# A fused attention and mixture-of-experts kernel: eight shared tiles inside the attention's tail, sends before the barrier, weights split step by step

## The chip, the core and the metric

One core of one Trainium2 chip. The metric is the device time of one launch in microseconds (us), median over runs. Engines: PE (TensorE, matmuls and transposes), DVE (VectorE), ACT (ScalarE), POOL (GpSimd), SP (SyncE, issues most DMAs). Each engine works its own instructions in order; semaphores tie them together.

## The reference

2048 tokens of width 256, one block of attention and one of experts, both gated by a modulation vector:

```python
h = layernorm(x) * (1 + ca) + sa
x = x + ga * attention(h)          # 16 heads of 16, a window of 64 keys, chunks of 64 tokens
h = layernorm(x) * (1 + cb) + sb
w, idx = router(h)                 # scores |u * silu(g)|, softmax over 16 experts, top 4 of probs + bias
y = sum_e coeff[:, e] * (silu(h @ Wg[e].T) * (h @ Wu[e].T)) @ Wd[e].T     # experts, inner width 176
z = (silu(h @ Sg.T) * (h @ Su.T)) @ Sd.T                                  # shared expert, inner width 352
x = x + gb * (y + z)
```

## The kernel before

Tokens are worked in 16 tiles of 128. Three blocks follow each other, with a barrier of all engines between them: `project_qkv`, `attention_and_routing` and `experts_and_output`. Matmuls are done in float32 pieces: each operand is split into a high part (copied by ACT to the type float32r) and a low part (raw minus high, by DVE or POOL), and `three` (L104, its matmuls are L108) does three products for each 128 rows of contraction. So each weight has to be split once, and each activation tile too.

`attention_and_routing` is written out tile by tile (`each_tile`). For tile n each engine has a `tile` function: scores for the row maxima (SB), scores transposed (TB, with the maxima fed back as a row of MM by an SP DMA, `put_max`, L670), exponentials on ACT (`exps`, L780), weighing of the values (`weigh`, L1171), output projection, residual sum x1 and second layernorm; h2 of a pair of tiles comes from POOL (`modulate`, L840 and L846). A pair then goes through router (PE, 32 columns), scores, softmax and choice (DVE: `route_scores`, `route_probs`, `route_choice`), ranks within each expert (a matmul with a triangle), and `place`. POOL's `send_rows` (L143) writes each token's row with four indirect DMAs a tile (eight a pair, each 1 KB of h2 and 128 bytes of weights and ids a row) to its slots in `xs_scr`, a table in HBM ordered by expert. x1 and h2 are also stored to HBM by token (`x1_scr`, `h2_scr`). SP loads the raw weights of experts 0 to 7 in tiles 0 to 3 (L720, L721); ACT issues the loads of experts 8 to 14 after the last tile (L159, L160).

After the last tile comes the tail: the last two pairs' routing, then `steps_table` on DVE, a chain of 20 small ops that makes of the counts by expert the list of steps (which 128 rows of `xs_scr`, which expert), two small matmuls and a copy (L1071). `fill_up` (L153) pads each expert's rows to full steps.

`experts_and_output` begins, on POOL, with the last pair's eight sends. SP loads the shared weights and expert 15, fills up the other 12 experts, waits for all sends and only then loads the rows of steps 0 to 3 (L1410). ACT and DVE first split 14 of 16 experts' weights (L1485, L1486, L1638, L1644; POOL the low parts of the down weights of experts 6 to 15, L1548) and the shared ones, then begin on x; PE waits in steps 0 to 2 for one expert each and in step 3 for all. The 80 steps run in `for_steps`: four, three rounds of a loop of 24, four. A step s on PE: gate-up of s (GU), transposes of x of s+2 (XT), down of s-2 (YP), transposes of the activations of s-1 (HT). ACT does silu, high parts and picks coefficients and ids; DVE the gating, low parts, and `y_gate`; POOL sends the 128 rows of results with an indirect DMA to `ys_scr` (L1566), four rows a token.

Then 16 tiles of the shared expert run through the same pipeline (`shared_gate_up`, `shared_down`), reading h2 by `load_h2` (L1400). Meanwhile SP loads x1 (`load_add`, L1432, 2 MB) and the routed results (`load_planes`, L1436, eight loads of 1 MB, two tiles each). POOL adds up four planes and x1 for tiles 2 to 15 (L1582); tiles 0 and 1 are `KEPT`: DVE adds their shared result to x1 first and folds their planes in `add_kept` (L1629, L1631, L1634). `add_late` (L1622) finishes the others. SP stores two tiles at a time.

What sets the order around the change: the written order of each engine's queue, SP's queue of DMAs (one queue for all of its loads and stores), and the barrier between the blocks. ACT's exponential and its silu belong to different tables; a change costs an ACT_TABLE_LOAD.

## Time and profile before

| | us |
|---|---|
| median of 3 runs (lowest, highest) | 652.47 (651.49, 655.09) |
| the profiled execution: time | 651.66 |
| the profiled execution: span of its core | 649.8 |
| PE busy, share of the span | 525.6, 81% |
| DVE busy | 399.7, 62% |
| POOL busy | 292.0, 45% |
| ACT busy | 281.3, 43% |
| mean granted clock of PE (1 is 2.4 GHz) | 0.885 |

PE is the busiest engine, but not evenly: in the page's row of 40 slices it is busy 9 tenths from slice 7 to 18 (115 to 309 us), 6 and less in slices 19 to 23 (309 to 390 us), and 9 again behind. The granted clock is 0.6 to 0.5 in those same slices. The time to be read is therefore that of a stage at a time, and within a stage what was waited for last.

### The profile page before, as it was taken

To read this page: it belongs to the slowest core of one execution; us is meant where nothing else is said; L and a number is where in the kernel's file an instruction comes from. 1 tells how busy PE (TensorE), PEld (TensorE's weight loads), DVE (VectorE), ACT (ScalarE), POOL (GpSimd) and SP (SyncE) were. 2 spreads that over 40 slices of the span, in tenths; PEclk is the share of its full clock that TensorE was granted. 3 is DMA by queue.
4 is the path that set the end of the run, shared out by engine and by line. 5 is a ranking of instruction groups with operands and counts; after the bars stand their busy time and mean duration, and the time that the engine had idled before them with its cause. 6 is when DMAs were issued, how large, how long until landed. Compare 5 with 4: busy or idle time off the path is not lost. (4 is left out here: it accounts for less than half of the span.)

```text
span 649.8 us, 13483 instructions
## 1 busy us (share of the span) xinstructions
PE 525.6 (81%) x3651; PEld 495.0 (76%) x3652; DVE 399.7 (62%) x1147; ACT 281.3 (43%) x739; POOL 292.0 (45%) x327
## 2 busy tenths in 40 slices
PE   1597991999999999999621038999999999997996
PEld 0287891898989889889520027998999899987896
DVE  3687721235476877877646937776777677743643
ACT  1242544234354454544110945555555555532231
POOL 5644420000123644654655895444444444429950
PEclk9887996589799999999655559999999999997999
DMA  7135587358745844823293732444344344379221
GB/s 213 50 103 184 189 232 208 90 142 215 194 107 146 219 140 136 223 69 101 82 288 112 254 108 79 135 126 124 118 135 122 120 122 135 117 270 411 100 79 48
DMA packets 63773, 98.26 MB, mean 151 GB/s; under 512 B 10069, under 2 KB 48852, under 8 KB 62380
## 3 DMA queue, kind: packets, MB, share of 16 engines
q1 hardware_dynamic: 52734, 70.69, 38.3%
q0 software_dynamic: 7232, 21.05, 8.8%
q10 hardware_dynamic: 3758, 5.93, 3.1%
q8 instruction: 23, 0.38, 0.2%
q14 instruction: 26, 0.21, 0.1%
HBM read 60.80 MB, written 40.17 MB: 155 GB/s over the span
## 5 line engine op out<-in xcount | busy, mean ns | idle before, releaser
L143 POOL DMA_INDIRECT xs_scr<-h,slot_u x64 | 73.9, 1154 | 63.5 <-PE TB L1161 26.7
L108 PE MATMUL GU<-gu_hi,xT 128*128 x320 | 85.5, 349 | 3.2 <-DVE lo L1638 2.2
L1601 DVE TENSOR_TENSOR h_act<-GU,g_act 128x176 f32<-128x176 f32 (+1 forms) x96 | 35.7, 372 | 60.2 <-ACT g_act L1475 59.7
L1171 PE MATMUL O<-raw,prob 128*128 128x99 f32 x512 | 72.1, 291 | 0.0
L1482 ACT ACTIVATE aT<-HT 88x256 fp32r<-88x256 f32 (+1 forms) x96 | 39.8, 416 | 70.7 <-PE HT L1708 70.6
L780 ACT ACTIVATE prob<-TB 128x512 f32<-128x512 f32 x64 | 38.2, 597 | 69.6 <-PE TB L1161 68.9
L108 PE MATMUL YP<-dn_hi,aT 88*128 x320 | 67.9, 304 | 0.0
L1698 PE MATMUL XT<-ident,x_st 128*128 128x128 f32 x192 | 38.3, 282 | 36.2 <-DMA x_st<-xs_scr 30.0
L1171 PEld LDWEIGHTS O<-raw,prob 128*128 128x128 f32 x512 | 67.5, 207 | 0.0
L1566 POOL DMA_INDIRECT ys_scr<-y_st,ids_st x40 | 38.4, 961 | 54.1 <-DVE y_st L1609 54.1
L1566 POOL DMA_INDIRECT ys_scr<-h,ids_st x40 | 38.3, 959 | 52.1 <-DVE h L1609 51.0
L1698 PEld LDWEIGHTS XT<-ident,x_st 128*128 128x128 f32 x192 | 26.6, 144 | 41.3 <-DMA x_st<-xs_scr 30.9
L108 PEld LDWEIGHTS GU<-gu_hi,xT 128*128 128x128 f32 x320 | 53.1, 193 | 4.8 <-issue 4.8
L1594 DVE TENSOR_TENSOR aT<-HT,aT 88x256 fp32r<-88x256 f32 (+1 forms) x96 | 44.6, 465 | 18.4 <-ACT aT L1482 9.0
L108 PE MATMUL GU<-lo,xT 128*128 x160 | 52.4, 328 | 0.0
L907 DVE TENSOR_REDUCE neg_m<-SB 128x4 f32<-128x512 f32 x64 | 42.1, 687 | 16.5 <-PE SB L1149 16.0
L108 PEld LDWEIGHTS YP<-dn_hi,aT 88*128 88x128 f32 x320 | 48.2, 188 | 4.5
L1475 ACT ACTIVATE g_act<-GU 128x176 f32<-128x176 f32 (+1 forms) x96 | 32.7, 341 | 41.4 <-PE GU L108 40.7
L1589 DVE TENSOR_TENSOR xT<-XT,xT 128x256 fp32r<-128x256 f32 x96 | 40.6, 423 | 15.1 <-ACT xT L1469 14.8
L1149 PEld LDWEIGHTS SB<-K,Q 97*128 97x128 f32 x256 | 43.5, 213 | 3.4
L108 PE MATMUL YP<-lo,aT 88*128 x160 | 44.8, 280 | 0.0
L1161 PEld LDWEIGHTS TB<-Q,K 97*128 97x128 f32 x256 | 41.9, 206 | 3.2
(197 smaller groups left out, 1251.1 us busy)
## 6 DMA issues: line engine op xcount, KB each, us to landing
x_st<-xs_scr SPq DMA_DIRECT2D x80, 144.0 KB
K<-k_scr SPq DMA_DIRECT2D x48, 192.0 KB, 3.7
planes<-ys_scr SPq DMA_DIRECT2D x8, 1024.0 KB, 12.5
k_scr<-k_ev SPq DMA_DIRECT2D x8, 768.0 KB, 4.7
QC<-q_scr SPq DMA_DIRECT2D x24, 256.0 KB, 4.3
q_scr<-q_ev SPq DMA_DIRECT2D x8, 512.0 KB, 3.0
raw<-in_egu SPq DMA_DIRECT2D x9, 352.0 KB
raw<-in_x SPq DMA_DIRECT2D x36, 64.0 KB, 2.8
```

The lines of the kernel that those rows point to most:

```text
L108: mm = eng.matmul(out, a, b, start=(i + j == 0), stop=(i == len(pairs) - 1 and j == 2))
L143: eng.indirect_dma_start(T["xs_scr"], bass.IndirectOffsetOnAxis(ap=T["slot_u"][:, par, t % 2, k:k + 1], axis=0), T["h2"][:, t, :], None).t ...
L780: eng.activation(prob[:, q, :], TB[q % 2][:, :], ACT.Exp, scale=SCALE).then_inc(exp_done, 1)
L907: eng.tensor_reduce(neg_m[:, p2, 4 * q:4 * q + 4], SB[q % 2][:, :].rearrange("p (h x) -> p h x", h=4), AX.X, ALU.max, negate=True).then_in ...
L1149: mm = eng.matmul(bank[:, hh * P:(hh + 1) * P], queries(t, 4 * q + hh), keys(par, 4 * q + hh, j), start=False, stop=True, skip_group_check ...
L1161: mm = eng.matmul(bank[:, hh * P:(hh + 1) * P], keys(par, 4 * q + hh, j), queries(t, 4 * q + hh), start=False, stop=True, skip_group_check ...
L1171: mm = eng.matmul(O[:, head // 8, at:at + WIDE * VC], prob[:, q, hh * P:(hh + 1) * P], VW[:, bass.ds(HEADS * n + head, WIDE), :].rearrange ...
L1482: eng.activation(aT[:, p2, 0, 0:k, :], HT[p2][0:FH, 0:k * P].rearrange("p (k x) -> p k x", k=k), ACT.Copy).then_inc(aT_hi, 1)
L1566: eng.indirect_dma_start(ys, bass.IndirectOffsetOnAxis(ap=ids_st[:, r:r + 1].bitcast(U32), axis=0), results(r % 8), None).then_inc(sent[q] ...
L1589: eng.tensor_tensor(xT[:, p2, 1, :, :], XT[p2][:, 0:D].rearrange("p (k x) -> p k x", k=KD), xT[:, p2, 0, :, :].bitcast(F32), ALU.subtract) ...
L1594: eng.tensor_tensor(aT[:, p2, 1, 0:k, :], HT[p2][0:FH, 0:k * P].rearrange("p (k x) -> p k x", k=k), aT[:, p2, 0, 0:k, :].bitcast(F32), ALU ...
L1698: mm = eng.transpose(XT[t % 2][:, k * P:(k + 1) * P], x_st[:, t, k * P:(k + 1) * P], ident[:, :])
```

## The change

- **Eight shared tiles early.** With `EARLY = 8`, half of the tokens (`by_tile`: tokens 0 to 511 and 1024 to 1535, in tiles of 8-row runs) get their shared expert inside the attention's tail. Their h2 is loaded into the space of `prob` and their x1 into `z_e`, each as two DMAs of 64 partitions, once the last weighing is done. The pipeline of gate-up, transposes and down is written between the routing steps of the last two pairs, on the banks of SB, TB, O and Y. The sum x1 + shared result goes back to `x1_scr` (`z_kept`). The shared weights are loaded at the attention's start and split in tiles 0 to 2. `steps_table` is cut in three parts between the tiles.
- **Sends before the barrier.** `dispatch` of the last pair is POOL's last work in the attention block. All 16 `fill_up` stand there too.
- **Weights.** No expert weights are loaded in tiles 0 to 3. Experts 0 to 4 are loaded after the last h2 is kept; 5 to 15 (5.8 MB) by SP in the expert block, behind the rows of steps 0 to 3. Five experts are split ahead of the steps (three before x, two behind), then one a step in steps 0 to 10; POOL takes all low parts of down weights. Step s on PE waits for expert s.
- **Loop.** 12 steps written out, two rounds of 32, 4 written out: 80 steps as before.
- **Last stage.** Eight shared tiles instead of 16. Ten tiles are `KEPT` (five groups folded by DVE in `add_kept`, the last two after all tiles), POOL folds six. x1, h2, planes and output move with two DMAs of 64 partitions where there was one of 128.

```diff
-UNROLL = 24
-STEPS_RUN = 8 + -(-(STEPS - 8) // UNROLL) * UNROLL
+UNROLL, HEAD, TAIL = 32, 12, 4
+STEPS_RUN = HEAD + TAIL + -(-(STEPS - HEAD - TAIL) // UNROLL) * UNROLL
...
-AHEAD, BY_V = 14, 6
+EARLY, AHEAD, LENT = 8, 5, 5
...
-    for t in range(4):
-        body(t, t, 0, t == 0, t == 3)
-    with eng.Fori(0, (count - 8) // UNROLL) as j:
+    for s in range(HEAD):
+        body(s, s, s // 4, s == 0, s == HEAD - 1)
+    with eng.Fori(0, (count - HEAD - TAIL) // UNROLL) as j:
         for u in range(UNROLL):
-            body(UNROLL * j + 4 + u, (4 + u) % UNROLL, UNROLL // 4 * j + 1 + u // 4, u == 0, u == UNROLL - 1)
-    for t in range(count - 4, count):
-        body(t, t % UNROLL, t // 4, t == count - 4, t == count - 1)
+            body(UNROLL * j + HEAD + u, (HEAD + u) % UNROLL, UNROLL // 4 * j + (HEAD + u) // 4, u == 0, u == UNROLL - 1)
+    for s in range(count - TAIL, count):
+        body(s, s % UNROLL, s // 4, s == count - TAIL, s == count - 1)
...
+def by_tile(scr):
+    return scr.rearrange("(c b r j) d -> c b r j d", c=2, b=2, j=EARLY)
...
+    x_e = prob[:, :, :].rearrange("p q x -> p (q x)").rearrange("p (n d) -> p n d", n=EARLY)
...
+        eng.dma_start(sgu_raw[:, :, :, :], A["sgu"]).then_inc(sgu_ld, 16)
+        eng.dma_start(sdn_raw[:, :, :], A["sd"]).then_inc(sdn_ld, 16)
         queries_in(1)
         put_max(0, 0)
...
-            if isinstance(n, int) and n < 4:
-                for x in range(FIRST // 4 * n, FIRST // 4 * (n + 1)):
-                    eng.dma_start(T["raw"][:, x, 0:W_GU], A["egu"][:, x].rearrange("p k x -> p (k x)")).then_inc(T["w_first"], 16)
-                    eng.dma_start(T["raw"][0:FH, x, W_GU:W_EXP], A["ed"][:, x].rearrange("p k x -> p (k x)")).then_inc(T["w_first"], 16)
         each_tile(tile)
+        eng.wait_ge(pv_mm, 4 * TILES)
+        for t in range(4):
+            eng.wait_ge(x1_st[t], 32 + 32 * (EARLY // 4))
+        for u in range(2):
+            eng.wait_ge(h2_st[u], 32 + 32 * (EARLY // 4))
+        for c in range(2):
+            eng.dma_start(x_e[c * CH:(c + 1) * CH], by_tile(T["h2_scr"])[c, 0]).then_inc(e_xld, 16)
+        for c in range(2):
+            eng.dma_start(z_e[c * CH:(c + 1) * CH], by_tile(T["x1_scr"])[c, 0]).then_inc(e_rld, 16)
         keep_x1(LAST, 3)
         keep_h2(PAIRS - 1, 1)
+        load_raw(eng, A, T, 0, LENT, T["w_first"])
         eng.wait_ge(tb, TB_PAD)
-        fill_up(nc, eng, A, T, 0, 4)
+        fill_up(nc, eng, A, T, 0, NE)
+        eng.wait_ge(e_z, EARLY)
+        for c in range(2):
+            eng.dma_start(by_tile(T["x1_scr"])[c, 0], z_e[c * CH:(c + 1) * CH]).then_inc(T["z_kept"], 16)
...
+        def x_hi(w):
+            p2 = w % 2
+            eng.wait_ge(e_xt, w + 1)
+            if w == 0:
+                eng.wait_ge(sh_lo, 2)
+            if w >= 2:
+                eng.wait_ge(e_gu, w - 1)
+            eng.activation(xT[:, p2, 0, :, :], O[:, p2, 0:D].rearrange("p (k x) -> p k x", k=KD), ACT.Copy).then_inc(e_xhi, 1)
...
+            if n in (1, 2):
+                split_shared(n - 1)
...
         router_exp(PAIRS - 2, 0)
+        x_hi(0)
+        x_hi(1)
         router_exp(PAIRS - 2, 1)
-        eng.wait_ge(pv_mm, 4 * TILES)
-        load_raw(eng, A, T, FIRST, FIRST + 4, T["w_rest"])
-        load_raw(eng, A, T, FIRST + 4, NE - 1, T["w_rest"])
+        gate(0)
+        x_hi(2)
         normalise_x1(PAIRS - 1, 1)
+        gate(1)
+        x_hi(3)
+        a_hi(0)
         h2_hi(PAIRS - 1)
+        gate(2)
+        x_hi(4)
+        a_hi(1)
         router_exp(PAIRS - 1, 0)
         router_exp(PAIRS - 1, 1)
+        for w in range(3, EARLY):
+            gate(w)
+            if w < EARLY - 2:
+                x_hi(w + 2)
+            a_hi(w - 1)
+        a_hi(EARLY - 1)
...
         weights(PAIRS - 1, TILES - 2, 1)
+        for j in range(2):
+            dispatch(PAIRS - 1, 2 + j, 1)
...
+            if n in (0, 1, 2):
+                split_shared(n)
...
         route_scores(PAIRS - 2)
+        x_lo(0)
+        x_lo(1)
         residual(LAST, 3, im, PAIRS - 1)
         moments(LAST, 3, PAIRS - 1)
         deviations(PAIRS - 1)
+        gating(0)
+        x_lo(2)
         route_probs(PAIRS - 2)
         route_choice(PAIRS - 2, 0)
+        gating(1)
+        x_lo(3)
+        a_lo(0)
         take_ranks(PAIRS - 2)
         place(PAIRS - 2)
         h2_lo(PAIRS - 1)
+        gating(2)
+        x_lo(4)
+        add_x1(0)
+        a_lo(1)
         route_scores(PAIRS - 1)
         route_probs(PAIRS - 1)
         route_choice(PAIRS - 1, 1)
+        gating(3)
+        x_lo(5)
         take_ranks(PAIRS - 1)
         place(PAIRS - 1)
         eng.wait_ge(cnt_mm, 1)
-        eng.tensor_copy(count[:, :], X[:, 0:NE]).then_inc(cnt_cp, 1)
-        steps_table()
+        eng.tensor_copy(count[:, :], X[:, 2 * NE:3 * NE]).then_inc(cnt_cp, 1)
+        steps_table(0)
+        for w in range(4, EARLY):
+            add_x1(w - 3)
+            a_lo(w - 2)
+            gating(w)
+            if w < EARLY - 2:
+                x_lo(w + 2)
+            if w < 6:
+                steps_table(w - 3)
+        keep_steps()
+        add_x1(EARLY - 3)
+        for w in (EARLY - 2, EARLY - 1):
+            a_lo(w)
+            add_x1(w)
...
+        def gate_up(w):
+            eng.wait_ge(e_xlo, w + 1)
+            if w >= 1:
+                eng.wait_ge(e_gated, w)
+            for u in range(2):
+                mm = three(eng, SB[u][:, 0:SH_I], [(xT[:, w % 2, 0, k, :], xT[:, w % 2, 1, k, :], sgu_hl[:, k, 0, u, :], sgu_hl[:, k, 1, u, :])
+                                                   for k in range(KD)])
+            mm.then_inc(e_gu, 1)
...
         project_out(LAST)
+        transpose_x(0)
+        transpose_x(1)
+        for w in range(2):
+            gate_up(w)
+            transpose_x(w + 2)
+        transpose_a(0)
         ranks(PAIRS - 2, 0)
         eng.wait_ge(p_dve, P_OPS * (PAIRS - 2) + 1)
         transpose_h2(PAIRS - 1, 1)
-        router(PAIRS - 1)
-        ranks(PAIRS - 1, 1)
-        eng.wait_ge(p_dve, P_OPS * (PAIRS - 1) + 1)
-        eng.matmul(X[:, 0:NE], tri[:, 1, :], msum[:, 0, 0, :], start=True, stop=True).then_inc(cnt_mm, 1)
+        for w in range(2, EARLY):
+            gate_up(w)
+            if w < EARLY - 2:
+                transpose_x(w + 2)
+            down(w - 2)
+            transpose_a(w - 1)
+            if w == 2:
+                router(PAIRS - 1)
+            if w == 3:
+                eng.wait_ge(r_dve, R_OPS * PAIRS)
+                eng.matmul(X[:, 2 * NE:3 * NE], tri[:, 1, :], msum[:, 0, 0, :], start=True, stop=True).then_inc(cnt_mm, 1)
+                ranks(PAIRS - 1, 1)
         eng.wait_ge(tb, TB_COL)
         for a in range(2):
             mm = eng.matmul(X[0:1, a * P:(a + 1) * P], entry_c[:, a:a + 1], ident[:, :], start=True, stop=True)
         mm.then_inc(col_mm, 1)
+        down(EARLY - 2)
+        transpose_a(EARLY - 1)
+        down(EARLY - 1)
...
+    KEPT = EARLY + 2
+    LOADED = (5, 4, 6, 0, 7, 1, 2, 3)
+    WHEN = {13: ((0, 4),), 14: ((1, 0),), 15: ((2, 1),), TILES: ((3, 2), (4, 3))}
+    FINISHED = (5, 4, 0, 6, 1, 7, 2, 3)
...
-        eng.dma_start(sgu_raw[:, :, :, :], A["sgu"]).then_inc(sgu_ld, 16)
-        eng.dma_start(sdn_raw[:, :, :], A["sd"]).then_inc(sdn_ld, 16)
-        load_raw(eng, A, T, NE - 1, NE, w_last)
-        fill_up(nc, eng, A, T, 4, NE)
         eng.wait_ge(pad_st, 16 * NE)
         for t in range(4):
             eng.wait_ge(T["disp"][t], 16 * TOPK * (TILES // 4) + 16)
         for s in range(4):
             load_x(s, s)
+        for q, (low, high) in enumerate(((LENT, FIRST), (FIRST, FIRST + 4), (FIRST + 4, NE))):
+            if q == 0:
+                eng.wait_ge(T["z_kept"], 32)
+            load_raw(eng, A, T, low, high, w_ld[q])
...
         def load_planes(g):
-            at = slice(2 * g, 2 * g + 2)
-            eng.dma_start(planes[:, at], ys[0:PLACES, :].rearrange("(p n k) d -> p n k d", p=P, k=TOPK)[:, at]).then_inc(four_ld[g], 16)
+            for c in range(2):
+                rows = ys[0:PLACES, :].rearrange("(t k) d -> t (k d)", k=TOPK)
+                eng.dma_start(planes[c * CH:(c + 1) * CH, 2 * g:2 * g + 2].rearrange("p n k d -> p n (k d)"),
+                              half_tiles(rows, c, 2 * g, 2 * g + 2)).then_inc(four_ld[g], 16)
...
-        for t in (2, 3):
-            send_rows(eng, T, t, (GROUPS - 1) % 2)
...
-        for e in range(BY_V, NE):
+        for e in range(FIRST):
...
+            if isinstance(s, int) and FIRST + s < NE:
+                dn_low(FIRST + s)
...
+            split_ahead(e)
         x_hi(0, 0)
         x_hi(1, 1)
+        for e in range(3, AHEAD):
+            split_ahead(e)
...
+            if isinstance(s, int) and s < HEAD:
                 eng.wait_ge(gu_lo, s + 1)
-                eng.wait_ge(dn_lo_v, s + 1)
-            if isinstance(s, int) and s == 3:
-                eng.wait_ge(gu_lo, NE)
-                eng.wait_ge(dn_lo_v, BY_V)
-                eng.wait_ge(dn_lo, NE - BY_V)
+                eng.wait_ge(dn_lo, s + 1)
...
+            if isinstance(s, int) and s == HEAD - 1:
+                eng.wait_ge(gu_lo, NE)
+                eng.wait_ge(dn_lo, NE)
```

## Rows read from the trace of the kernel before

**Rows 1.** Busy time by stage: stretch, length, PE, PEld, DVE, ACT, POOL (instructions), clock, DMA share, GB/s.
```profile
320.00:357.50 37.50, 9.96 (x41) 8.23 (x41) 19.52 (x90) 2.54 (x7) 21.81 (x35) 0.50 0.60 190
...
357.50:384.40 26.90, 0.00 (x0) 0.00 (x0) 18.73 (x23) 19.12 (x30) 23.91 (x14) 0.50 0.62 200
...
395.80:568.80 173.00, 171.37 (x1231) 162.74 (x1232) 122.67 (x310) 99.05 (x380) 73.79 (x77) 1.00 0.41 123
...
568.80:649.80 81.00, 69.31 (x493) 67.23 (x491) 36.11 (x71) 21.63 (x48) 43.07 (x46) 0.95 0.48 182
```

**Rows 2.** Timeline of the tail: start, length, engine, line, op, tiles, [idle before, releaser].
```profile
321.07 1.63 PE L108 MATMUL Y<-wo_hl,oT 128*128 128x256 f32 x6
...
334.00 1.26 POOL L846 TENSOR_TENSOR h<-h2t,mod 128x512 f32<-128x512 f32 x1 [4.28 <-DMA xs_scr<-h,slot_u]
...
337.90 2.74 PE L108 MATMUL X<-r_hl,h2T 128*128 128x32 f32 x12 [1.41 <-DVE h2T L959]
...
346.01 0.18 DVE L1009 TENSOR_TENSOR msum<-msum,mask_e 128x16 fp32r<-128x16 f32 x1
...
354.45 0.41 DVE L1071 CAST step_i<-X 1x256 int32<-1x256 f32 x1 [1.10 <-PE X L1288]
...
357.67 0.79 ACT L1485 ACTIVATE gu_hi<-raw 128x704 fp32r<-128x704 f32 x1 [14.65 <-PEq L1826]
```

**Rows 3.** The chain that ended last, behind the barrier: start, length, what.
```profile
366.74 10.53 POOL xs_scr L143
...
381.85 2.56 DMA x_st<-xs_scr
...
392.86 2.89 DVE lo L1638
...
414.61 0.96 PE GU L108 x6
```

**Rows 4.** Timeline of the last stage.
```profile
581.07 0.64 SPq L1400 DMA_DIRECT2D x_st<-h_scr  x1
...
591.27 0.69 PE L1698 MATMUL XT<-ident,x_st 128*128 128x128 f32 x2 [4.01 <-DMA x_st<-h_scr]
...
591.61 2.91 PE L108 MATMUL YP<-sdn_hl,aT 88*128 88x256 f32 x12
...
601.19 1.21 DVE L1629 TENSOR_TENSOR planes<-planes 128x1024 f32<-128x1024 f32 x1
...
613.24 2.17 PE L108 MATMUL GU<-sgu_hl,xT 128*128 128x352 f32 x12
...
617.24 2.16 PE L108 MATMUL GU<-sgu_hl,xT 128*128 128x352 f32 x12
...
646.93 0.42 DVE L1622 TENSOR_TENSOR to_add<-YP,planes 128x256 f32<-128x256 f32 x1 [1.77 <-PE YP L108]
```

**Rows 5.** Timeline of PE in tile 3 of the attention.
```profile
158.40 0.50 PE L1159 MATMUL TB<-MM,mask_key 127*128 127x512 f32 x1 [1.14 <-DMA MM<-mT]
```

**Rows 6.** Short stretches, columns as in rows 1 (some without PEld).
```profile
141.00:142.50 1.50, 1.50 (x15) 1.48 (x15) 0.00 (x0) 1.09 (x3) 0.00 (x0) 1.00 0.90 217
...
160.00:172.00 12.00, 12.00 (x63) 11.61 (x64) 3.42 (x11) 5.31 (x9) 2.55 (x2) 0.59 0.55 137
...
327.00:331.00 4.00, 0.04 (x1) 0.04 (x1) 3.15 (x14) 1.02 (x2) 2.39 (x3) 0.50 1.03 361
...
583.00:585.00 2.00, 2.00 (x19) 1.98 (x18) 0.92 (x3) 0.74 (x2) 0.41 (x1) 1.00 1.00 422
...
597.00:600.00 3.00, 3.00 (x26) 2.98 (x25) 1.28 (x3) 0.79 (x3) 2.84 (x4) 1.00 1.04 426
```

**Rows 7.** Timeline of ACT in the first expert steps.
```profile
387.62 1.28 ACT L1475 ACT_TABLE_LOAD   x1
...
390.77 0.30 ACT L1475 ACTIVATE g_act<-GU 128x176 f32<-128x176 f32 x1
...
393.25 0.29 ACT L1475 ACTIVATE g_act<-GU 128x176 f32<-128x176 f32 x1
```

336 lines of the change are left out of this document (203 added, 133 removed).

## The prediction

> **What bounds the kernel now.** I read the busy time by stage first, then the timeline of the seam between attention and experts, then the chain of waits, then the timeline of the last stage. The reader should see four stretches. In the attention's tail (320 to 357.5 us) PE is busy 10 of 37.5 us, and from 357.5 to 384.4 it does nothing [rows 1]. The expert steps run from 395.8 to 568.8 with PE busy 171 of 173 us: 77 steps, 2.25 us each, PE-bound. The last stage, 16 shared tiles, is 81 us with PE busy 69 [rows 1].
>
> The tail is one dependent chain: last projection at 321.07, last pair's h2 at 334.00, router at 337.90, last choice ending at 346.2, step table at 354.45, first expert work 2.8 us later, at 357.67 [rows 2]. Behind the barrier the chain is first the last pair's eight sends on POOL, one of which holds POOL for 10.53 us, then the load of the first step's rows at 381.85, then splitting of weights (on DVE from 392.86 for 2.89 us), behind which step 3's gate-up starts at 395.8; step 11 starts at 414.61 [rows 3]. So about 60 us of PE are nearly free, and 16 shared tiles of 4.0 us each (613.24 to 617.24) [rows 4] stand elsewhere. The change pours eight of them into the gap. The question is what each of its parts makes late.
>
> All times below are on the clock of the profiled execution of before (span 649.8, time 651.66; the median of the runs is 652.47, 0.8 more). With G I mean the start of a gate-up.
>
> **1. Attention, main part: -3 us (-7 to +3).** Sixteen loads of raw weights (4.3 MB) leave SP's queue in tiles 0 to 3; two loads (1.1 MB) of shared weights come in before tile 0. In before, PE waits 1.14 us for the 8 KB row MM at 158.40 [rows 5], which had weights ahead of it in the queue, and the window 160 to 172 then has clock 0.59 [rows 6]: five sixths of it at the lower level (1.2 GHz), some 5 us lost. Without the weights both should go: -6 at best. I count half, because DVE and ACT get the splits of the shared weights in tiles 0 to 2 (three ops and two, on 1,024 or 1,408 columns; DVE took 1.21 us for 1,024 at 601.19 [rows 4]), each of which can hold the next tile's maxima or exponentials a microsecond, and because the new loads can delay the first MM row.
>
> **2. Attention, tail: the experts start at about 382 instead of 357.7: +24 us (+20 to +44).** The tile work in the tail isn't free, because it sits on the same in-order engines as the chain. Up to the router of the last pair, PE now has three gate-ups, one down and their transposes; at a full clock that costs a tile 4.0 us [rows 4], and I place the router's end at 343 instead of 340.6, since in before the last h2 waited 4.28 us for landing sends behind weight loads that are now gone [rows 2]. ACT adds two table loads before the last tiles and moves one (1.28 each) [rows 7]; they stand before a wait and are mostly covered. From the router's end the choice takes 5.6 us as before (340.6 to 346.2). Then gating, rank and table parts alternate on DVE with a_lo and add_x1, and PE does tiles 3 to 7: 32 us from router to the last add_x1, which is four times 4.0 us, plus the 6 us before the choice ends, plus about 10 us in which PE waits for DVE's tables and for the last tile's own chain. With 1 us of SP issue and the 2.8 us of the barrier that is 343 + 32 + 3.8 = 379. I add 3 us for one stretch at the lower clock level, as the new work has gaps of a microsecond or more: 382. The upper bound is the whole tail at 1.2 GHz: eight tiles at 8 instead of 4 us would fill 322 to 398 with PE work, start 402. POOL's last sends (16 of about 1.3 us; one took 10.53 [rows 3]) end near 365 to 372 and are hidden, and so are the 16 fills on SP. The lower bound is 378.
>
> **3. From the experts' start to step 11: 51 us instead of 56.9: -6 us (-19 to -1).** What is removed: eight sends (the x load waits for them until 381.85 [rows 3]) and 9 of 14 splits ahead. What is added: SP issues the first four x loads and then 11 experts of weights, 5.8 MB, and only then x of step 4, on the same queue. At the 361 GB/s that a weight load showed (327 to 331) [rows 6] that is 16 us. It starts about 5.5 us after the opening, behind the wait for the z stores, so x of step 4 lands about 25 us after it, while PE wants it at about 13 (its transpose stands in step 2). That this queue keeps order is shown twice: MM above, and the 128 KB load of a tile issued at 581.07 behind 3 MB of planes, for which PE waited 4.01 us until 591.27 [rows 4]. So steps 0 to 2 run, PE idles some 10 us, and restarts at the low level for about 5 us, as it did at 591.27, where a down took 2.91 us [rows 4]; from 597 on the clock was 1.00 again [rows 6]. Behind that ACT sets the pace: a step with the split of one expert took 2.48 us (390.77 to 393.25) [rows 7]. DVE needs about the same, and a single split there once took it 2.89 us [rows 3], while POOL did splits of its own. I take 2.7 us a step. From 25: 10.5 us to gate-up 5, then 6 steps of 2.6 to 2.7: 51. The Trainium skill's page "DMA: Bandwidth & Descriptors" (Two DMAs through the same engine are not ordered) says that descriptors of one queue start in order; by that rule the stall stands, without it this part would be 38.
>
> **4. Loop: -1 us.** Two rounds of 32 steps for three of 24: one loop edge fewer, about a microsecond; bounds 0 and -2. PE-bound steps are otherwise untouched.
>
> **5. Last stage: 62 us instead of 81: -19 us (-26 to -15).** Eight tiles of 4.0 us leave: -32. But the stage also has fixed work: 2 MB of x1 and 8.4 MB of planes, and now DVE folds five groups where it folded one. A fold's first op took 1.21 us (601.19) [rows 4], its other two are half the size: 2.7 us a group, two of them after the last tile: +5.5. And each of these loads is now two, on 64 partitions each. In before, planes on 128 partitions moved at 422 GB/s (583 to 585), while loads of K on 32 partitions, back to back on the same queue, moved at 217 GB/s at a DMA share of 0.9 (141 to 142.5) [rows 6]. I take 225 for the halves, as K is the nearer row: planes need 37 us instead of 20. The h2 of tile 14, behind three planes, then lands 28 us into the stage instead of 22; tile 13 starts at 32, tile 15 at 41, its down ends at 54, two folds and the store (the last add in before is at 646.93, 2.9 us from the end [rows 4]) make 62. At the full rate the same count gives 55. The Trainium skill's page "SBUF — State Buffer" (Can I just issue two DMAs to hit both halves?) says no: they serialize at half the ports. It speaks against this edit, and the K row agrees.
>
> **Sum:** -3 + 24.3 - 6 - 1 - 19 = -4.7: 651.66 - 4.7 = 647.
>
> **Rivals.**
> (a) *Full-rate halves.* The two 64-partition loads overlap in the rings: part 5 is -26, the time 640. For it: K's loads are small (192 KB) beside a half's 512 KB; against it: the 217.
> (b) *No stall on x.* Small loads slip between the weights, or weights land faster: part 3 gives 38 instead of 51: 634. For it: no row shows an x load of a step behind weights; against it: MM and the h2 load.
> (c) *Slower: the tail at the lower clock.* PE was at 1.2 GHz all through 320 to 384 with little work [rows 1]. If shared tiles mixed with the 32-column router and waits don't raise it, each tile from the fourth on costs 8 us instead of 4, the experts start near 400, the time is 665. It decides from about two tiles on: every tile at 1.2 GHz adds 4 us, so with two more such tiles than the one I counted the change is at 655. For it: gaps of 1.4 us around the last choice; against it: 5 us of such dense work sufficed at 591.
> (d) *It isn't hidden at all*: the tile work delays the router chain one for one (ranks and table wait behind gate-ups on PE). Then the start is 357.7 + 32 = 390, the time 655.
>
> **How the numbers follow.** Forecast case (parts as taken, each within some microseconds): 0.50, 641 to 653 by itself. (a) 0.17, (b) 0.10, (c) 0.12, (d) 0.11. 0.5% is 3.3 us, about what a measurement of this kernel can tell from no change: faster is below 649.2, slower above 655.8. The forecast case gives 0.33 faster, 0.15 same, 0.02 slower; (a) and (b) 0.27 faster; (c) and (d) 0.05 same, 0.18 slower. Faster 0.60, same 0.20, slower 0.20. The range leaves out the upper half of (c) and the lower half of (b): 634 to 660.
>
> **What would show it.** Part 1: no wait for MM near 158, and no window at 0.6 behind it. Part 2: the first weight split on ACT at 378 to 386 (less part 1), the granted clock at 1.0 for most of the tail; right before it add_x1. Part 3: PE waiting in its third step for x_st, some 10 us, ending with the last weights' landing; steps of 2.5 to 2.9 us to the eleventh. Part 5: DMA at 215 to 240 GB/s for planes, at 400 if (a) holds; two folds on DVE after the last add. I am wrong if the experts start before 375 or after 392, or if steps 2 and 3 follow each other without a wait.

## The result and the profile after

The change makes the kernel slower: 670.04 us against 650.9 us, ratio 1.029 with a 95% interval of 1.025 to 1.033. Executions of one kernel differ by about 1% either way with the granted clock (before: 642 to 660 us at clocks of 0.88 to 0.90), so each time below is a median with its ratio to before on the same chip, and the ratios leave out the slow executions of either kernel. The profiled execution of after took 670.54 us (span 668.6), that of before 651.66 (span 649.8): 18.8 us to explain, where I had forecast -4.7.

The stages of after, to be laid beside [rows 1]. Columns: stretch, length, PE, PEld, DVE, ACT, POOL busy (instructions), granted clock, DMA share, GB/s. They are: attention's main part, its tail, the first expert steps, PE's wait for step 4's x, steps 3 to 13, the loop, the last stage.

```profile
110.00:323.80 213.80, 198.23 (x1427) 187.66 (x1427) 139.75 (x423) 92.94 (x161) 75.30 (x115) 0.90 0.46 127
323.80:383.50 59.70, 47.36 (x276) 44.06 (x276) 34.54 (x122) 17.00 (x34) 28.54 (x42) 0.79 0.58 175
383.50:398.50 15.00, 7.02 (x28) 6.18 (x28) 10.69 (x9) 7.95 (x20) 9.24 (x9) 0.55 1.01 289
398.50:415.30 16.80, 0.00 (x0) 0.00 (x0) 2.94 (x6) 3.63 (x10) 2.90 (x2) 0.56 0.86 248
415.30:452.80 37.50, 31.55 (x187) 29.51 (x187) 25.93 (x54) 23.93 (x74) 25.54 (x20) 0.83 0.27 77
452.80:601.20 148.40, 146.69 (x1059) 139.73 (x1057) 104.83 (x265) 84.68 (x328) 63.45 (x66) 1.00 0.42 125
601.20:668.60 67.40, 41.90 (x253) 39.92 (x250) 32.00 (x51) 10.99 (x24) 21.36 (x22) 0.78 0.86 203
```

The fourth line is the first thing to see: 16.8 us in which PE does nothing, while the DMA engines are at a share of 0.86. The last line is the second: eight tiles of 4.0 us would be 32 us, the stage has 67, and the DMA moves 203 GB/s where [rows 6] show 422. The first line is to be read with its counterpart in before, which no group of rows has. The clock is the same 0.90 in both, and PE is busy for nearly the same time; idle it is 3.4 us longer in after (15.6 us against 12.2, counted between the first score matmul and the last projection):

```profile
111.30:321.00 209.70, 197.52 (x1426) 187.52 (x1426) 133.96 (x420) 90.82 (x159) 74.98 (x115) 0.90 0.53 142
```

Where PE waits behind the barrier (timeline: start, length, engine, line, operation, [idle before, releaser]), and what SP does meanwhile (SPq rows are DMA issues):

```profile
390.82 1.12 PE L1880 MATMUL XT<-ident,x_st 128*128 128x128 f32 x4 [9.63 <-DMA x_st<-xs_scr]
415.35 0.69 PE L1880 MATMUL XT<-ident,x_st 128*128 128x128 f32 x2 [16.91 <-DMA x_st<-xs_scr]
445.84 0.95 PE L108 MATMUL GU<-gu_hi,xT 128*128 x2 [3.39 <-POOL lo L1736]
...
390.74 2.12 SPq L165 DMA_DIRECT2D raw<-in_egu  x1
392.90 5.10 SPq L166 DMA_DIRECT2D raw<-in_ed  x1
398.79 4.43 SPq L1598 DMA_DIRECT2D x_st<-xs_scr  x2
```

Issuing the last load pair of weights (experts 12 to 15) holds SP for 7.2 us; only then, at 398.79, is x of step 4 issued, though ACT had freed its slot at 394.9, and it is there 16.5 us later. The third row is a wait that I had not seen at all: step 12 waits until POOL has formed the low weights of all experts.

The last stage, timeline of PE:

```profile
613.20 0.69 PE L1880 MATMUL XT<-ident,x_st 128*128 128x128 f32 x2 [3.10 <-DMA x_st<-h_scr]
632.51 0.69 PE L1880 MATMUL XT<-ident,x_st 128*128 128x128 f32 x2 [8.49 <-DMA x_st<-h_scr]
656.76 2.93 PE L108 MATMUL YP<-sdn_hl,aT 88*128 88x256 f32 x12 [1.85 <-DVE aT L1783]
```

Two waits for h2, 11.6 us. The granted clock is 0.77 from the first to the end of the second (613.2 to 632.5) and 0.74 behind it, so PE is at the lower level (1.2 GHz) for about half of that time: the last down took 2.93 us, as that of 2.91 us in [rows 4] did after a wait.

**Stage by stage**, for the profiled execution of each kernel (us; main part: from the start of the first score matmul, at 108 to 111, to the start of the last projection; tail: to ACT's first expert split; G0, G14: gate-ups of steps 0 and 14, from that split on; loop: from G14 to the first shared tile; last: to the end of the span):

| kernel | main | tail | G0 | G14 | loop | last | span |
|---|---|---|---|---|---|---|---|
| before | 209.8 | 36.6 | 28.5 | 63.3 | 147.9 | 80.9 | 649.8 |
| after | 214.0 | 59.8 | 9.0 | 69.2 | 148.4 | 67.4 | 668.6 |
| b1_sends | 210.2 | 48.7 | 21.1 | 59.7 | 147.6 | 83.3 | 659.7 |
| e8_behind | 213.9 | 60.6 | 17.6 | 76.0 | 148.6 | 67.8 | 677.3 |
| e1_pieces | 218.0 | 59.6 | 8.9 | 59.1 | 148.4 | 67.5 | 662.7 |
| e5_twice | 213.8 | 60.8 | 8.9 | 65.3 | 148.4 | 66.7 | 664.9 |
| e2_whole | 215.7 | 57.8 | 8.4 | 68.3 | 148.5 | 57.4 | 658.7 |
| e9_h2_first | 213.4 | 60.1 | 8.8 | 66.7 | 148.2 | 62.3 | 661.4 |
| e3_late_split | 219.7 | 60.3 | 8.7 | 68.9 | 148.4 | 67.2 | 673.6 |
| e6_pool_split | 212.4 | 61.0 | 8.9 | 69.0 | 148.6 | 67.5 | 666.7 |
| e4_combined | 216.2 | 55.0 | 9.5 | 57.1 | 148.4 | 51.6 | 637.6 |
| e7_comb_pool | 212.6 | 52.1 | 8.4 | 57.4 | 148.3 | 50.5 | 631.1 |
| e7_again | 202.8 | 55.7 | 8.4 | 56.4 | 148.3 | 51.8 | 625.3 |
| e10_seam | 210.5 | 57.6 | 8.4 | 54.0 | 148.4 | 51.6 | 632.1 |

### The profile page after: what moved, and what is told of

It reads as the page before. It is cut to its first block and busy times, and to the rows that moved or that the text cites. A ratio compares the mean times of both kernels' runs of the same rounds, so it can differ in the third digit from the quotient of the medians.

```text
span 668.6 us, 13409 instructions
## 1 busy us (share of the span) xinstructions
PE 541.7 (81%) x3651; PEld 509.3 (76%) x3652; DVE 412.0 (62%) x1153; ACT 281.5 (42%) x741; POOL 270.9 (41%) x309
## 5 line engine op out<-in xcount | busy, mean ns | idle before, releaser
L143 POOL DMA_INDIRECT xs_scr<-h,slot_u x64 | 62.7, 979 | 59.3 <-PE TB L1301 26.8
L108 PE MATMUL YP<-dn_hi,aT 88*128 x320 | 70.1, 312 | 3.4 <-DVE aT L1783 3.4
L1311 PEld LDWEIGHTS O<-raw,prob 128*128 128x128 f32 x512 | 67.5, 207 | 0.0
L1880 PE MATMUL XT<-ident,x_st 128*128 128x128 f32 x176 | 35.9, 289 | 38.7 <-DMA x_st<-xs_scr 26.5
L1675 ACT ACTIVATE aT<-HT 88x256 fp32r<-88x256 f32 (+1 forms) x88 | 35.1, 400 | 62.0 <-PE HT L1890 62.0
L1790 DVE TENSOR_TENSOR h_act<-GU,g_act 128x176 f32<-128x176 f32 (+1 forms) x88 | 31.4, 357 | 47.8 <-ACT g_act L1668 47.8
L1753 POOL DMA_INDIRECT ys_scr<-h,ids_st x40 | 40.5, 1012 | 47.8 <-DVE h L1798 44.4
L1778 DVE TENSOR_TENSOR xT<-XT,xT 128x256 fp32r<-128x256 f32 x88 | 37.2, 422 | 26.6 <-ACT xT L1662 26.4
L976 DVE TENSOR_REDUCE neg_m<-SB 128x4 f32<-128x512 f32 x64 | 42.2, 687 | 17.4 <-PE SB L1289 16.8
L1783 DVE TENSOR_TENSOR aT<-HT,aT 88x256 fp32r<-88x256 f32 (+1 forms) x88 | 39.0, 443 | 12.9 <-ACT aT L1675 4.9
L1662 ACT ACTIVATE xT<-XT 128x256 fp32r<-128x256 f32 x88 | 33.6, 382 | 30.6 <-PE XT L1880 30.5
L1286 PE MATMUL SB<-mask_key,mask_qry 126*128 126x512 f32 x64 | 32.7, 511 | 16.3 <-ACT Q L797 13.6
```

The lines of the kernel that those rows point to most:

```text
L108: mm = eng.matmul(out, a, b, start=(i + j == 0), stop=(i == len(pairs) - 1 and j == 2))
L143: eng.indirect_dma_start(T["xs_scr"], bass.IndirectOffsetOnAxis(ap=T["slot_u"][:, par, t % 2, k:k + 1], axis=0), T["h2"][:, t, :], None).t ...
L976: eng.tensor_reduce(neg_m[:, p2, 4 * q:4 * q + 4], SB[q % 2][:, :].rearrange("p (h x) -> p h x", h=4), AX.X, ALU.max, negate=True).then_in ...
L1311: mm = eng.matmul(O[:, head // 8, at:at + WIDE * VC], prob[:, q, hh * P:(hh + 1) * P], VW[:, bass.ds(HEADS * n + head, WIDE), :].rearrange ...
L1662: eng.activation(xT[:, p2, 0, :, :], XT[p2][:, 0:D].rearrange("p (k x) -> p k x", k=KD), ACT.Copy).then_inc(xT_hi2, 1)
L1675: eng.activation(aT[:, p2, 0, 0:k, :], HT[p2][0:FH, 0:k * P].rearrange("p (k x) -> p k x", k=k), ACT.Copy).then_inc(aT_hi, 1)
```

## The experiments

The ratios are given with their 95% intervals. Single stages are read from one trace of each kernel, so a difference of a few microseconds between two kernels in a stage counts only where a wait in the trace or several kernels together bear it out.

**1. The order of SP's queue.** 

> The changed kernel with one edit: the weights of experts 8 to 15 are no longer loaded ahead of step 4's x on SP's queue, but in four pieces of two experts, each behind the x load of one of the steps 4 to 7. Theory (the queue's order holds x of step 4 back, in the changed kernel by 16.91 us of waiting at 415.35): the wait falls below 5 us, step 11's gate-up comes 8 to 14 us earlier than 55.75 us after the experts' start, and the whole is 656 to 662 instead of 670. Rival (the DMA engines are full with 5.8 MB whatever the order): x of step 4 still waits over 10 us, or as much is waited for raw weights by ACT at steps 3 to 10, and the whole stays within 2 us of 670.

```diff
-        for q, (low, high) in enumerate(((LENT, FIRST), (FIRST, FIRST + 4), (FIRST + 4, NE))):
-            if q == 0:
-                eng.wait_ge(T["z_kept"], 32)
-            load_raw(eng, A, T, low, high, w_ld[q])
+        eng.wait_ge(T["z_kept"], 32)
+        load_raw(eng, A, T, LENT, FIRST, w_ld[0])
...
                 load_x(s + 4, r % 4)
+                if isinstance(s, int) and s < 4:
+                    load_raw(eng, A, T, FIRST + 2 * s, FIRST + 2 * s + 2, piece_ld[s])
```

Measured: 661.98 us, ratio 1.013 [1.004, 1.023], after being at 1.029. PE's waits for x in its timeline are now:

```profile
402.92 0.44 PE L1883 MATMUL XT<-ident,x_st 128*128 128x128 f32 x2 [0.96 <-DMA x_st<-xs_scr]
...
413.11 0.44 PE L1883 MATMUL XT<-ident,x_st 128*128 128x128 f32 x2 [1.84 <-DMA x_st<-xs_scr]
...
418.50 0.44 PE L1883 MATMUL XT<-ident,x_st 128*128 128x128 f32 x2 [1.53 <-DMA x_st<-xs_scr]
...
423.70 0.69 PE L1883 MATMUL XT<-ident,x_st 128*128 128x128 f32 x2 [2.86 <-DMA x_st<-xs_scr]
```

16.9 us in one piece have become 7.2 in four; step 3 comes 18.7 us after the start instead of 33.9, step 14 at 59.1 instead of 69.2. Step 11 comes 7.5 us earlier, at 48.3, a little less than the 8 to 14 that I had expected. The same bytes come from the same DMA engines in both kernels, and ACT waits for raw weights no longer than in after (once, 2.78 us against 2.89). So the stall was the order of one queue, and the rival (full engines whatever the order) falls.

**2. Half the partitions, half the rate.** 

> The changed kernel with one edit: the scratches of x1, h2 and the results hold their tokens in another order, so that every load and store of all 128 partitions is one DMA instead of two of 64 partitions each (x_e, z_e, the z store, h2, x1 and the planes of the last stage; the output's stores stay in two halves). Theory (a load of 64 partitions goes at about half the rate: 203 to 223 GB/s in the last stage of the changed kernel against 422 in that of the kernel before): the planes land at 300 GB/s or more, the wait of 8.49 us at 632.51 goes, and the last stage is 59 to 62 us instead of 67.4, the whole 661 to 666. Rival (the last stage is bound by PE at a lower clock and by the adds on POOL and DVE): the rate rises, but the stage stays at 66 to 68 and the whole within 1.5 us of 670.

```diff
-            for c in range(2):
-                rows = ys[0:PLACES, :].rearrange("(t k) d -> t (k d)", k=TOPK)
-                eng.dma_start(planes[c * CH:(c + 1) * CH, 2 * g:2 * g + 2].rearrange("p n k d -> p n (k d)"),
-                              half_tiles(rows, c, 2 * g, 2 * g + 2)).then_inc(four_ld[g], 16)
+            rows = ys[0:PLACES, :].rearrange("(t k) d -> t (k d)", k=TOPK)
+            eng.dma_start(planes[:, 2 * g:2 * g + 2].rearrange("p n k d -> p n (k d)"),
+                          both_halves(rows, 2 * g, 2 * g + 2)).then_inc(four_ld[g], 16)
...
-    ids = (p // CH * (S_LEN // 2) + p % CH)[:, None] + CH * np.arange(TILES)[None, :]
+    ids = (p // CH * (S_LEN // 4) + p % CH)[:, None] + n // 8 * (S_LEN // 2) + n % 8 * CH
```

Measured: 658.79 us, ratio 1.014 [1.010, 1.019]; the last stage 57.4 us. The GB/s of the last stage in 40 slices, first of after, then of e2_whole, and under each its planes (size, median us from issue to landing):

```profile
GB/s 155 289 196 281 274 241 259 26 19 233 228 228 223 218 194 228 228 227 234 233 184 257 218 204 228 228 233 204 218 218 223 217 303 379 104 71 84 155 55 101
...
planes<-ys_scr SPq DMA_DIRECT2D x16, 512.0 KB, 17.1
```

```profile
GB/s 159 222 412 366 417 330 80 31 85 335 432 420 420 437 192 359 379 410 426 443 415 426 437 375 193 6 134 48 6 182 182 0 152 30 11 170 61 121 98 84
...
planes<-ys_scr SPq DMA_DIRECT2D x8, 1024.0 KB, 13.1
```

Some 225 against some 425 GB/s for the same 8.4 MB. The rate is 1.9 times as high with one edit. The Trainium skill's page "SBUF — State Buffer" (Can I just issue two DMAs to hit both halves?) says that only one transfer over all 128 partitions reaches all ports, and the two rates agree. The theory holds (the stage is even shorter than the 59 to 62 us expected), and the rival (PE's clock and the adds) falls.

**3. The order inside the last stage.** 

> The changed kernel with one edit: in the last stage the h2 loads of tiles 14 and 15 are issued ahead of all the planes instead of behind three and four of the eight groups of them. Theory (the 8.49 us wait at 632.51 is the queue's order, as at 591.27 in the kernel before): no wait over 1 us for h2 in the last stage, but the planes still land at 203 to 223 GB/s and set the end: the last stage is 64 to 67 us instead of 67.4. Rival (the order alone is what costs): the last stage is 57 to 60 us. Third (h2 waits all the same, since the engines are full): it stays at 67.4 with a wait of 5 us or more.

```diff
-        for n in range(EARLY + 4, EARLY + 6):
+        for n in range(EARLY + 4, TILES):
             load_h2(n)
...
-        for g in LOADED[0:3]:
+        for g in LOADED:
             load_planes(g)
```

Measured: 666.45 us, ratio 1.032 [1.025, 1.040], not apart from after. The 8.49 us wait is gone, one of 2.81 is left, more than the 1 us that the theory allowed; the stage is 62.3 us, at 220 GB/s and a DMA share of 0.90:

```profile
610.80 0.44 PE L1875 MATMUL XT<-ident,x_st 128*128 128x128 f32 x2 [2.81 <-DMA x_st<-h_scr]
...
649.50 2.93 PE L108 MATMUL YP<-sdn_hl,aT 88*128 88x256 f32 x12 [6.37 <-DVE aT L1778]
```

The wait has moved: PE's last down now waits 6.37 us for DVE, which itself sits behind a group of planes. 5 us less than after and 2 us below the theory's span; the rival's 57 to 60 would need the rate as well: order is worth 5 us, rate 10 (e2_whole), and with both mended the stage is 51.6 (e4_combined).

**4. The sends.** Alone on the kernel before, and undone in the kernel after.

> The kernel before with one part of the change alone: the last pair's eight sends are issued ahead of the barrier instead of behind it. Theory (the first steps are held by sends until 381.85, then by splits): step 0's x lands earlier, but the 14 splits ahead still set step 3 at 395.8, and the whole stays within 1.5 us of before; a part of the sends moves in front of the barrier. Rival (the sends alone are what holds the start of the experts, and POOL's own splits wait behind them): the whole is 5 to 9 us faster. Third: the queue must be empty at the barrier, and it opens as much later: slower by up to 5 us.

> The changed kernel with one part undone: the last pair's eight sends stand behind the barrier again. Theory (ahead of the barrier they end at 366 us, 15 us before the tail does, and are hidden; behind it they collide with DVE's splits, as in the kernel before): the experts start within 1 us of 383.5, but step 0's gate-up comes 15 to 25 us after the start instead of 9.0, and the whole is 3 to 10 us longer than the changed kernel. Rival (the tail shortens when DVE and POOL have less to do, by as much as is lost behind it): the whole within 2 us of the changed kernel.

```diff
         weights(PAIRS - 1, TILES - 2, 1)
+        for j in range(2):
+            dispatch(PAIRS - 1, 2 + j, 1)
...
-                eng.wait_ge(disp[t], 16 * TOPK * (TILES // 4) + 16)
...
-        for t in (2, 3):
-            send_rows(eng, T, t, (GROUPS - 1) % 2)
-
```

The cut shows b1_sends against before (the wait that goes is SP's, at the attention's end); e8_behind makes the same move the other way in after.

b1_sends: 660.69 us, ratio 1.011 [1.003, 1.019]: slower. My expectation of no change and the first rival (5 to 9 us faster) fall, the third was the right one: the medians are 1.1% apart (7 us; 0.3 to 1.9% by the interval, where the rival had up to 5 us), the two traces 9.9 us. That the barrier waits for the sends to land was argued; the trace has only the time between them. The timelines of POOL, ACT, SP and PE:

```profile
362.28 0.96 POOL L143 DMA_INDIRECT xs_scr<-h,slot_u  x1 [0.30 <-issue]
...
369.14 0.79 ACT L1486 ACTIVATE gu_hi<-raw 128x704 fp32r<-128x704 f32 x1 [26.03 <-PEq L1824]
...
375.89 7.43 SPq L153 DMA_DIRECT2D xs_scr<-in_pads  x8
...
387.93 0.69 PE L1696 MATMUL XT<-ident,x_st 128*128 128x128 f32 x2 [33.43 <-DMA x_st<-xs_scr]
```

The barrier opens 5.9 us after the last send's issue ends, and the experts' start moves from 357.67 to 369.14. Behind it x of step 0 still isn't there before 387.9 (before: 381.85 to 384.4 [rows 3]): SP issues twelve fills until 383.3, ahead of x. The chain of the sends had a second one of nearly the same length beside it. G14 comes 59.7 us after the start instead of 63.3, so of 12 us given 3.6 come back.

e8_behind: 679.55 us, ratio 1.046 [1.038, 1.053], 10.5 us above after by the two medians' ratios. The tail is as long without the sends (60.6 against 59.8), G0 comes at 17.6 us instead of 9.0, G14 at 76.0 instead of 69.2. So in the changed kernel the sends are hidden behind the tail's tiles, and having them there is worth 10 us; in the kernel before nothing hides them. e8_behind bears its theory out (G0 at 15 to 25 us after the start), b1_sends does not.

**5. Who paces steps 5 to 12.** 

> e1_pieces with one suspected cost doubled: in steps 0 to 7 POOL forms the low part of an expert's down weights twice, once into a spare tile that nothing reads (8 more operations of 1.4 us). Theory (once x is there, POOL paces steps 5 to 12 with a split and a send a step, 2.45 to 2.6 us, where PE alone needs 2.2): each of steps 5 to 12 is 1 to 1.4 us longer, step 14's gate-up comes 66 to 71 us after the experts' start instead of 59.1, the whole 7 to 12 us above e1_pieces. Rival (ACT's splits pace these steps, POOL has slack): step 14 within 2 us of 59.1.

```diff
+                eng.tensor_tensor(spare[:, :], raw[0:FH, e, W_GU:W_EXP],
+                                  dn_hi[:, e, :].bitcast(F32), ALU.subtract).then_inc(again, 1)
+                eng.wait_ge(again, s + 1)
                 dn_low(e)
```

667.37 us, ratio 1.034 [1.026, 1.042]. The waits of step 12, first of e1_pieces, then of e5_twice:

```profile
440.87 0.95 PE L108 MATMUL GU<-gu_hi,xT 128*128 x2 [1.99 <-POOL lo L1739]
```

```profile
443.50 0.95 PE L108 MATMUL GU<-gu_hi,xT 128*128 x2 [9.85 <-POOL lo L1742]
```

Step 11 isn't later at all (46.7 us after the start, 48.3 in e1_pieces): the eight added operations, some 11 us, are paid at step 12 in one wait, 7.9 us longer. Both answers were too simple. POOL forms expert 8 + s in step s, so it is far ahead of what steps 5 to 11 ask for, and its own work isn't what paces them. They take 2.6 us each in after. Whether that is ACT's pace or DVE's no run decides: from 423.4 to 439.3, in 15.9 us, ACT is busy 14.1 and DVE 14.6, and PE's waits there are for DVE's aT. But step 12, ahead of the loop, asks for all sixteen. What POOL owes by then is waited for, and PE then runs two steps at the lower level: in after, between 445.8 and 452.8, the clock was 0.58.

```profile
436.30:439.30 3.00, 2.46 (x20) 1.00 0.38 102
439.30:445.80 6.50, 2.59 (x18) 0.93 0.37 97
445.80:452.80 7.00, 6.96 (x33) 0.58 0.14 41
```

**6. The splits of the shared weights in the attention.**

> The changed kernel with one edit: the splits of the shared weights on DVE and ACT come in tiles 4 to 6 of the attention instead of tiles 0 to 2. Theory (three DVE and two ACT operations, laid into tiles 0 to 2, open gaps in which the clock falls, and these cost the 4.3 us that the attention is longer than before): the attention's main part is 3 to 5 us shorter than 214.0, the whole 665 to 667. Rival (the clock's falls in the first tiles come whatever is there): the main part stays within 1 us of 214.0.

> The changed kernel with one edit: the five operations that split the shared weights in tiles 0 to 2 of the attention run on POOL, which is idle there, instead of three on DVE and two on ACT. Theory (these operations hold DVE and ACT and open the gaps in which the clock falls a second time): the second fall between 136 and 184 us goes, the attention's main part is 208 to 211 us instead of 214.0 to 219.7, the whole 3 to 6 us shorter than the changed kernel. Rival (the clock falls a second time whatever DVE and ACT do, or POOL's operations slow DVE's as much): the main part stays at 213 or more.

```diff
-            if n in (0, 1, 2):
-                split_shared(n)
+            if n in (4, 5, 6):
+                split_shared(n - 4)
```

That is e3_late_split. e6_pool_split has the five operations in POOL's tiles 0 to 2 instead. e3_late_split: 672.2 us, ratio 1.023 [1.012, 1.033]; e6_pool_split: 668.05, ratio 1.024 [1.014, 1.034]; by the whole time neither is apart from after. The main parts say more: 219.7 us with the splits late, where I had expected 3 to 5 us less than 214.0; 212.4 with them on POOL, between the theory's 208 to 211 and the rival's 213 and more. PE and its clock from 136 us on (stretch, length, PE busy, clock, DMA share, GB/s), of after, e3_late_split and e6_pool_split:

```profile
136.00:148.00 12.00, 10.47 (x84) 1.00 0.64 165
148.00:160.00 12.00, 11.96 (x59) 0.58 0.16 34
...
184.00:220.00 36.00, 33.59 (x271) 1.00 0.53 147
```

```profile
148.00:160.00 12.00, 12.00 (x98) 1.00 0.56 131
...
184.00:220.00 36.00, 33.14 (x221) 0.83 0.47 131
```

```profile
148.00:160.00 12.00, 12.00 (x97) 0.99 0.48 111
160.00:172.00 12.00, 11.55 (x93) 1.00 0.46 114
...
184.00:220.00 36.00, 33.60 (x271) 1.00 0.56 152
```

In after the stretch ahead of the fall has PE busy 10.5 of 12 us, and where the fall comes PE has just waited for the row maxima of DVE, which had been at a split until 146.2; it does so once more a tile later, behind DVE's split at 160.7:

```profile
148.04 0.79 PE L1286 MATMUL SB<-mask_key,mask_qry 126*128 126x512 f32 x1 [1.57 <-DVE neg_m L976]
...
163.91 0.47 PE L1286 MATMUL SB<-mask_key,mask_qry 126*128 126x512 f32 x1 [0.93 <-DVE neg_m L976]
```

With the splits in tiles 4 to 6 the same wait (0.74 us at 197.6, 0.92 at 213.3) and two falls come between 184 and 225, where no other kernel has one; with them on POOL there is no fall between the first rise and 308. The time from the first score matmul of tile 3 to that of tile 5 puts a price on it (us):

| kernels | PE waits there for | tiles 3 and 4 |
|---|---|---|
| before, b1_sends | the row MM | 26.4 |
| after | DVE's maxima | 28.2 |
| six others with the splits on DVE and ACT in tiles 0 to 2 | DVE's maxima | 25.0 to 32.5 |
| e3_late_split | neither | 21.1 |
| the four with the splits on POOL | neither | 21.1 |

So taking the weights out of the queue does give 5.3 us (26.4 to 21.1), and the splits on DVE and ACT took them back and 1.8 us more in after. Idle time is the smaller part of it: the rest is the lower level behind the wait. Not every such wait has a fall behind it: in tile 10 of after PE waits 1.14 us at once and idles 1.8 in all, at a clock of 1.00. What decides it, no run shows.

The length of the whole main part is a poorer measure. Seven kernels with the splits on DVE and ACT in tiles 0 to 2 have 213.4 to 218.0 us, four with them on POOL 202.8 to 212.6, and before and b1_sends, without them, 209.8 and 210.2; but one program has 212.6 us in one execution (e7_comb_pool) and 202.8 in another (e7_again), of which 8.8 us lie in tiles 1 and 2, since the clock first rose at 151 us in the one and at 131 in the other. When it does, the runs leave open.

**7. Together.**

> The changed kernel with four edits together: loads of all 128 partitions as one DMA (as in e2_whole); the shared tiles' sums lie over the weights of experts 8 and 9 instead of 5 to 7, so that ten experts' weights (0 to 7, 10, 11) are loaded ahead of the barrier and six behind it, 8 and 9 ahead of step 4's x, 12 to 15 behind it; the first four x loads go ahead of the sums' store; and in the last stage all h2 tiles are loaded ahead of the planes. Theory (three waits for data, at x of step 4, at raw weights in steps 3 to 8 and at h2 in the last stage, were what the change lost): step 14's gate-up comes 46 to 52 us after the experts' start (69.2 in the changed kernel, 68.3 in e2_whole, 59.1 in e1_pieces), the last stage is 49 to 53 us (57.4 in e2_whole), the whole 632 to 645. Rival (steps 3 to 12 are paced by splits on POOL, ACT and DVE, not by data): step 14 at 56 us or later, the whole 646 to 652.

> e4_combined with the shared weights' splits on POOL as in e6_pool_split. Theory: the two gains add, the whole is 3 to 6 us below e4_combined's. Rival: nothing of it is left, within 1.5 us of e4_combined.

```diff
-        load_raw(eng, A, T, 0, LENT, T["w_first"])
+        load_raw(eng, A, T, 0, FIRST - 1, T["w_first"])
+        load_raw(eng, A, T, FIRST + 2, FIRST + 4, T["w_first"])
...
+        load_raw(eng, A, T, FIRST - 1, FIRST, T["w_first"])
...
-        at_x1, at_z = (TILES * HEADS + WIDE - 1) * VC, LENT * W_EXP
+        at_x1, at_z = (TILES * HEADS + WIDE - 1) * VC, FIRST * W_EXP
```

e4_combined: 638.51 us, ratio 0.980 [0.972, 0.988]. e7_comb_pool: 626.89 us, ratio 0.964 [0.956, 0.973], and once more:

> e7_comb_pool once more, as the measure for e10_seam on the same chip: 622 to 637.

628.16 us, ratio 0.969 [0.961, 0.977]. Both kernels beat before and after. e4_combined's time is in the range expected. The splits on POOL seem worth more than the 3 to 6 us expected, though the intervals of e4_combined and e7_again overlap. The last stage came out as expected (51.6 and 50.5 us), step 14 did not: 57 us after the start, where I had expected 46 to 52; on this the rival (56 us or later, paced by splits and not by data) was right. In e7_comb_pool:

```profile
391.57 0.44 PE L1884 MATMUL XT<-ident,x_st 128*128 128x128 f32 x2 [1.64 <-DMA x_st<-xs_scr]
396.86 0.69 PE L1884 MATMUL XT<-ident,x_st 128*128 128x128 f32 x2 [2.20 <-DMA x_st<-xs_scr]
...
425.98 0.95 PE L108 MATMUL GU<-gu_hi,xT 128*128 x2 [3.38 <-POOL lo L1740]
```

Small waits for x remain, then the pace of the splits, then POOL's debt at step 12. The tail is 52 to 58 us in these kernels instead of 60, at a clock of 0.88 instead of 0.79 in e7_comb_pool; why, no run shows.

**8. The seam.** 

> e7_comb_pool with the order of three queues at the experts' start changed: SP loads x of step 4 ahead of its wait for the sums' store and of the weights of experts 8 and 9; ACT copies the coefficients of steps 0 and 1 (which free x's slots) ahead of the splits of experts 3 and 4; POOL forms a step's low weights ahead of its send instead of behind it. Theory (x of steps 4 to 6 is waited for 1.6, 2.2 and 0.7 us, and POOL's last split 3.4 us ahead of step 12): the waits for x fall below 1 us in sum, step 14's gate-up comes 51 to 55 us after the start instead of 57.4, the whole 3 to 6 us below e7_comb_pool's. Rival (ACT, DVE and POOL each have 2.45 to 2.6 us of work a step, so what one wait gives the next takes): within 1.5 us of e7_comb_pool.

```diff
             q = r // 2 % 2
+            if isinstance(s, int) and FIRST + s < NE:
+                dn_low(FIRST + s)
...
+                if isinstance(s, int) and s == 0:
+                    eng.wait_ge(T["z_kept"], 16)
```

631.36 us, ratio 0.975 [0.969, 0.982]: not apart from e7_again's 0.969 on the same chip. Step 14 did come earlier, at 54.0 us against 57.4 and 56.4, as the theory had it, but the waits for x did not fall below 1 us (2.1 and 1.3 are left), POOL's of 3.32 stays, and 3 us are less than what the attention's clock moves from one execution to the next (main part 210.5 here, 202.8 in e7_again). The gain is seen in the trace, not in the time.

## Why the prediction was wrong, step by step

The time was 23.5 us above the forecast (18.8 + 4.7). By its own parts, in us:

| part | forecast | measured | off |
|---|---|---|---|
| 1 attention, main part | -3 | +2.7 | 5.7 |
| 2 tail | +24.3 | +23.2 | -1.1 |
| 3 start to step 11 | -6 | -0.9 | 5.1 |
| steps 11 to 14 | no term | +6.9 | 6.9 |
| 4 loop | -1 | +0.5 | 1.5 |
| 5 last stage | -19 | -13.5 | 5.5 |

(Steps 3 and 11 to 14 are counted in one view, in which step 11 of before starts at 414.36, so 56.7 us after the start; the 56.9 of the prediction, from 414.61, is the start of the same step in the view of the chain.)

**Part 1: the step "without the weights both should go".** (The +2.7 is a main part longer by 4.2 and a first matmul 1.5 earlier.) The wait for MM did go, but not the clock's fall: it moved from 160 to 172 [rows 6] to 148 to 160, and the mean clock of the main part stayed at 0.90. "Each of which can hold the next tile's maxima a microsecond" was right: the waits are 1.57 and 0.93 us. But I priced the microsecond and not the clock behind it: tiles 3 and 4 take 28.2 us, 26.4 in before, and 21.1 where neither weights nor splits stand in the way (experiment 6). So the gain of 5 to 6 us was there, and the change's own splits spent it. Of the 4.2 us, 1.8 are these two tiles, 0.5 is tile 1, and 0.8 each are tiles 10 and 12, which b1_sends shows too, without any split.

**Part 2: right**, in its size and in its reason: add_x1 of the last tile at 381.23, ACT's first split at 383.52, the router's end at 346.5 (forecast 343, of which 2.7 us are part 1's). A part of the match is luck: from the router's end to the last add_x1 took 35.1 us, as forecast with the added 3 (32 + 3), but the clock was 0.83 in it, which is 12 us at the lower level in two stretches where I had added 3 us for one, and the barrier and SP's issue took 1.9 us and not 3.8. Rival (c), the start near 400, did not come, though the clock of the tail is 0.79 and not 1.0. Rival (d), one for one, would have been 390. That POOL's last sends are hidden is shown by e8_behind.

**Part 3: the mechanism right, the size off.** PE idled for x of step 4, 16.9 us and not 10, since x landed 31.8 us after the start and not 25. The term that failed is the 361 GB/s: behind the barrier the weights came at 289 and 248 GB/s, with the x loads and the sums' store beside them, and SP stood 7.2 us in the issue itself, so that x joined the queue 15.3 us after the start, some 3 us later than it could have (in e1_pieces it did so after 12.0). The pace of 2.6 to 2.7 us a step was right (18.1 us from step 4 to 11); e5_twice shows that POOL does not set it, and whether ACT does, as I wrote, stays open. Rival (b), no stall, falls. The Trainium skill's page "DMA: Bandwidth & Descriptors" (Two DMAs through the same engine are not ordered) has the descriptors within one queue of one DMA engine start in order; e1_pieces agrees.

**The missing term: steps 11 to 14.** My count ended at step 11 because before's chain did. Splits that are "one expert a step" end in a wait for all of them at the end of the head, and I never asked who is late there. POOL was, by 3.4 us, and the clock behind it did the rest: 13.5 us for three steps that took 6.6 in before. This was the largest single error, and nothing of it stood in the range's bounds.

**Part 5: the rate right, the queue's length short.** 225 GB/s was what the halves gave, and rival (a), full rate, falls. What I had too small is the wait: h2 of tile 14 was there 31 us into the stage, not 28, the other wait (3.10 us at 613.20) was not in the count, and from it to the end PE ran at a clock of 0.77 and then 0.74. The last down ended 58.5 us into the stage and not 54, the folds and the store behind it took 8.9 us and not 8.

**The sum.** In part 1, behind step 11 and in part 5 the error has one form: a wait or a few microseconds of work were priced by their own length, and the lower clock behind them not, or only once. All errors but one have the same sign, while the range of 634 to 660 let them cancel: even with the 6.9 us of the head's end added its upper end is below 670.

## What to carry to other kernels

Work moved into a gap is nearly free only there; ask what it drives out and what it covers. Here 5.8 MB of weight loads had to go behind the barrier and became a stall (10 us by e1_pieces), and eight sends turned from exposed to hidden (e8_behind against b1_sends). When splitting work "one a step", find the point at which the last of it is asked for, and see which engine owes what by then. Put small urgent loads ahead of large ones in a queue, load all partitions with one DMA, and count for each wait on PE, even one of 1.6 us as in tile 3, the chance of some more at the lower clock.
